# A cross-attention opening reordered: loads, bank emptying, one-hot key rows and the output weight's low halves

**Profile.** The page is one execution under the profiler, slowest core; times in us unless marked ns, Lnnn a source line. Parts: engine busy times, 40 slices in busy tenths (PEclk is TensorE's granted clock), DMA queues, the critical chain, the costliest instruction groups (busy, mean ns, idle before and its releaser), DMA issues. The chain is left out here.

```text
span 1681.0 us, 39957 instructions
## 1 busy us (share of the span) xinstructions
PE 1598.5 (95%) x17296; PEld 1104.8 (66%) x17296; DVE 1159.8 (69%) x1436; ACT 769.6 (46%) x976; POOL 484.0 (29%) x416
## 2 busy tenths in 40 slices
PE   6999999999999999999999999878399999999997
PEld 4666666666666667666666766656157777777775
DVE  6678568568567657657657766577887666766766
ACT  5345336435435445444445435446445444444441
POOL 5423322232232132123122246432143311100133
PEclk9999999999999999999999999988699999999999
DMA  7444243253234234234233234440068566555644
GB/s 250 117 121 115 61 124 89 49 135 96 49 106 109 49 89 126 49 89 117 58 89 101 63 88 130 132 179 4 22 187 276 163 206 204 172 182 170 200 124 118
DMA packets 103209, 202.07 MB, mean 120 GB/s; under 512 B 25771, under 2 KB 27819, under 8 KB 102906
## 3 DMA queue, kind: packets, MB, share of 16 engines
q1 hardware_dynamic: 92314, 169.49, 35.1%
q0 software_dynamic: 10720, 30.02, 6.4%
HBM read 127.36 MB, written 18.90 MB: 87 GB/s over the span
## 5 line engine op out<-in xcount | busy, mean ns | idle before, releaser
L690 DVE TENSOR_REDUCE mx<-sc 128x4 f32<-128x2048 f32 x128 | 293.2, 2291 | 52.9 <-PE sc L941 52.0
L902 PE MATMUL proj<-w_hi,ctx 128*128 128x256 f16 x2048 | 268.5, 274 | 14.1 <-ACT ctx L470 9.1
L518 ACT ACTIVATE stage_w<-sc 128x1024 f32<-128x1024 f32 x256 | 248.3, 1025 | 69.3 <-PE sc L975 68.5
L916 PE MATMUL proj<-ctx,w_hi 128*128 128x512 f16 x1024 | 253.4, 380 | 0.0
L902 PEld LDWEIGHTS proj<-w_hi,ctx 128*128 128x128 f16 x2048 | 190.4, 98 | 64.5 <-issue 36.5
L481 ACT ACTIVATE stage_w<-proj 128x512 f32<-128x512 f32 x128 | 76.4, 597 | 320.2 <-PE proj L902 320.2
L414 POOL TENSOR_TENSOR acc_g<-stage_w 128x1024 f32<-128x1024 f32 x31 | 73.9, 2383 | 430.9 <-ACT stage_w L518 430.8
L710 DVE TENSOR_TENSOR acc_v<-acc_v,stage_w 128x1024 f32<-128x1024 f32 x93 | 115.6, 1243 | 87.2 <-ACT stage_w L518 84.4
L1224 DVE SCALAR_TENSOR_TENSOR w_lo<-stage_w,w_hi 128x2048 f16<-128x2048 f32 x64 | 144.8, 2293 | 34.2 <-ACT w_hi L1218 34.2
L916 PEld LDWEIGHTS proj<-ctx,w_hi 128*128 128x128 f16 x1024 | 91.1, 98 | 113.6 <-issue 18.7
L650 DVE SCALAR_TENSOR_TENSOR k_lo<-proj,k_hi 128x512 f16<-128x512 f32 x128 | 88.0, 688 | 99.6 <-ACT k_hi L490 99.6
(11 more groups left out here) (361 smaller groups left out, 2462.5 us busy)
## 6 DMA issues: line engine op xcount, KB each, us to landing
stage_w<-in_w SPq DMA_DIRECT2D x64, 1024.0 KB, 6.2
ctx_stage<-in_ctxT SPq DMA_DIRECT2D x64, 512.0 KB, 5.1
stage_w<-k_hi SPq DMA_DIRECT2D x256, 128.0 KB, 2.4
stage_w<-k_lo SPq DMA_DIRECT2D x128, 128.0 KB, 2.7
wq_f<-in_wiT POOLq DMA_DIRECT2D x24, 256.0 KB, 3.8
xg<-xbuf POOLq DMA_DIRECT2D x28, 176.0 KB, 4.3
obuf<-o_sb POOLq DMA_DIRECT2D x28, 176.0 KB, 3.5
xbuf<-final SPq DMA_DIRECT2D x17, 256.0 KB
```

What stands on the lines that cost most here:

```text
L518: act.activation(probs[:, u % 4, :], unit_scores(u), ACT.Exp, scale=1.0 / sqrt(HD)).then_inc(e_ready, 1)
L690: dve.tensor_reduce(mx[:, :, kb], sc[:, :, :], AX.X, ALU.max).then_inc(m_read, 1)
L902: last = pe.matmul(out, x_part[:, kb, e, col:col + P], w_part[:, 2, e, wv], start=term == 0 and e == 0, stop=term == 2 and e == EC - 1)
L916: last = pe.matmul(proj[at % 2][:, :], w_part[:, 1, e, P * (g % G):P * (g % G) + P], x_part[:, kb, e, :], start=term == 0 and e == 0, stop ...
```

**Timings so far.**

| | before |
|---|---|
| measured runs | 1681.79, 1685.16, 1686.6 us; median 1685.16 |
| profiled execution | 1682.83 us, span 1681.0 us |
| TensorE busy (matmul) | 1598.5 us, 95% |
| VectorE, ScalarE, GpSimd busy | 1159.8, 769.6, 484.0 us |
| HBM read, written | 127.36 MB, 18.90 MB |

**Reference program.**

```python
Q = (layernorm(x) @ Wq.T).reshape(B, 128, 16, 32)
K = (context @ Wk.T).reshape(B, 2048, 16, 32)
V = (context @ Wv.T).reshape(B, 2048, 16, 32)
attn = softmax(einsum('bqhd,bkhd->bhqk', Q, K) / sqrt(32))
x = x + einsum('bhqk,bkhd->bqhd', attn, V).reshape(B, 128, 512) @ Wo.T
```

**Modification.**

- The sync queue's loads stand in another order: context pieces 4 and 5 ahead of the query weight, 6 and 7 behind it, then the value weight's second half, the output weight, and the other seven batches of x last.
- ScalarE empties value banks between the context splits; VectorE's list is reordered.
- The one-hot rows are no longer made by a memset of 32 rows and four GpSimd products with the identity, but by two memsets and four transfers of one row each, from `k_lo`, whose first four rows hold ones until the first key block is split.
- The output weight's low halves are made behind the first group's maxima, not in the opening. TensorE waits for single halves where it waited for whole sets.

```diff
@@ -225,6 +225,7 @@
         FIRST_USES = 8
         LAST_V = 3 * 8
         LEAD = 1
+        ROWS_SET = 16 * GH
 
         def weight_piece(n):
 
@@ -320,14 +321,16 @@
                 load_ctx(0, 3)
                 load_w(1, ALL_COLS, w_in[1])
                 sp.dma_start(x1[:, 0, :], x[0]).then_inc(x0_in, 16)
-                load_w(0, MORE_COLS, x0_in)
+                load_ctx(0, 4)
+                load_ctx(0, 5)
                 load_w(2, ALL_COLS, w_in[2])
-                for s in range(4, 8):
-                    load_ctx(0, s)
-                sp.dma_start(x1[:, 1:B, :], x[1:B].rearrange("b p d -> p b d")).then_inc(x_in, 16)
+                load_ctx(0, 6)
+                load_ctx(0, 7)
+                load_w(0, MORE_COLS, wo_in)
                 for n, half in enumerate((acc_v, acc_g)):
                     sp.dma_start(half.rearrange("p (c d) -> p c d", c=2),
                                  woT.rearrange("(c p) d -> p c d", p=P)[:, 2 * n:2 * n + 2, :]).then_inc(wo_in, 16)
+                sp.dma_start(x1[:, 1:B, :], x[1:B].rearrange("b p d -> p b d")).then_inc(x_in, 16)
 
                 def body(b, last):
                     if not first_batch(b):
@@ -355,11 +358,11 @@
 
             @block.gpsimd
             def _(gp):
-                gp.memset(ks[QK:P, :, :], 1.0).then_inc(rows_set, 1)
-                gp.wait_ge(rows_set, 1)
+                gp.memset(k_lo[0:GH, :], 1.0).then_inc(rows_set, 1)
+                gp.memset(flat[QK:QKM, 12288:16384], 0.0).then_inc(rows_set, 1)
+                gp.wait_ge(rows_set, 2)
                 for j in range(GH):
-                    gp.tensor_scalar(ks[QK:P, j, :], ks[QK:P, j, :], ident[QK:P, QK + j:QK + j + 1], 0.0,
-                                     ALU.mult, ALU.add).then_inc(rows_set, 1)
+                    gp.dma_start(ks[QK + j:QK + j + 1, j, :], k_lo[j:j + 1, :]).then_inc(first_qs_in, 16)
 
                 def load_weight(n, round_trip):
 
@@ -459,7 +462,7 @@
             @block.scalar
             def _(act):
                 def split_w(i, cols=ALL_COLS):
-                    act.wait_ge(*((x0_in, 32) if cols == MORE_COLS else (w_in[i], 16)))
+                    act.wait_ge(*((wo_in, 48) if cols == MORE_COLS else (w_in[i], 16)))
                     act.activation(w_hi[:, W_ORDER[i], :, cols], w_stage[i][:, :, cols], ACT.Copy, scale=WSCALE).then_inc(w_hi_ready, 1)
 
                 def split_ctx(b, s):
@@ -507,6 +510,8 @@
                 def exp(b, g, u):
                     e = 32 * b + UNITS * g + u
                     act.wait_ge(s_ready, e + 1)
+                    if first_batch(b) and g == 0 and u == 0:
+                        act.wait_ge(w_lo_ready, 4)
                     if not (first_batch(b) and g == 0 and u < 4):
                         act.wait_ge(pv_done, e - 3)
                         k = 4 * g + 16 * b
@@ -542,36 +547,37 @@
                 def split_q(b):
                     act.wait_ge(q_ready, b + 1)
                     if isinstance(b, int) and b == 1:
-                        act.wait_ge(first_qs_in, 192)
+                        act.wait_ge(first_qs_in, ROWS_SET + 192)
                     elif not first_batch(b):
                         act.wait_ge(qs_in, 192 * (b - 1))
                     act.activation(q_hi[:, :, :], misc[:, :].rearrange("p (g t) -> p g t", g=G), ACT.Copy,
                                    scale=1.0 / WSCALE).then_inc(q_split_hi, 1)
 
                 split_w(0, FIRST_COLS)
-                for s in range(4):
-                    split_ctx(0, s)
+                split_ctx(0, 0)
+                split_ctx(0, 1)
+                empty_bank(-1, LAST_V)
+                split_ctx(0, 2)
+                split_ctx(0, 3)
                 split_w(1)
-                empty_bank(-1, LAST_V)
+                empty_bank(-1, LAST_V + 1)
+                empty_bank(-1, LAST_V + 2)
                 std(0)
                 split_ctx(0, 4)
-                empty_bank(-1, LAST_V + 1)
+                empty_bank(-1, LAST_V + 3)
                 split_ctx(0, 5)
+                empty_bank(-1, LAST_V + 4)
+                split_xt(0)
                 split_w(2)
-                empty_bank(-1, LAST_V + 2)
+                empty_bank(-1, LAST_V + 5)
                 split_ctx(0, 6)
-                empty_bank(-1, LAST_V + 3)
                 split_ctx(0, 7)
-                split_xt(0)
+                empty_bank(-1, LAST_V + 6)
                 split_w(0, MORE_COLS)
-                empty_bank(-1, LAST_V + 4)
-                empty_bank(-1, LAST_V + 5)
-                empty_bank(-1, LAST_V + 6)
-                act.wait_ge(wo_in, 32)
+                split_q(0)
                 for n, half in enumerate((acc_v, acc_g)):
                     act.activation(wo_hi[:, 2 * n:2 * n + 2, :], half.rearrange("p (c d) -> p c d", c=2), ACT.Copy,
                                    scale=WSCALE).then_inc(w_hi_ready, 1)
-                split_q(0)
                 empty_bank(-1, LAST_V + 7)
 
                 def body(b, last):
@@ -645,6 +651,8 @@
 
                 def split_k(b, g, kb):
                     dve.wait_ge(proj_act, use_k(b, g, kb) + 1)
+                    if first_batch(b) and g == 0 and kb == 0:
+                        dve.wait_ge(first_qs_in, ROWS_SET)
                     where = USES.index(("k", g or NEXT_K, kb))
                     part = (slice(None), slice(512 * kb, 512 * kb + 512))
                     dve.scalar_tensor_tensor(k_lo[part], proj[where % 2][:, :], 1.0 / WSCALE,
@@ -732,29 +740,30 @@
                 split_w(0, FIRST_COLS)
                 for s in range(4):
                     split_ctx(0, s)
-                split_w(1)
-                dve.wait_ge(x0_in, 32)
+                dve.wait_ge(x0_in, 16)
                 steps.did(dve.bn_stats(st[:, 0, :], x1[:, 0, :]))
                 variance(range(1), steps)
+                split_w(1)
                 dve.wait_ge(std_ready, 1)
                 rsqrt_from_std(dve, steps, rs[:, 0:1], tmp[:, 0:1], var[:, 0:1])
                 normalise(0)
                 split_ctx(0, 4)
                 split_ctx(0, 5)
+                split_k(0, 0, 0)
+                split_xt(0)
                 split_w(2)
+                split_k(0, 0, 1)
                 split_ctx(0, 6)
                 split_ctx(0, 7)
-                split_xt(0)
-                for kb in range(KB - 1):
-                    split_k(0, 0, kb)
-                    if kb == 0:
-                        split_w(0, MORE_COLS, 4)
-                for n, half in enumerate((acc_v, acc_g)):
+                split_k(0, 0, 2)
+                split_q(0)
+                split_w(0, MORE_COLS, 4)
+                split_k(0, 0, 3)
+
+                def split_wo(n, half):
                     dve.wait_ge(w_hi_ready, 4 + n + 1)
                     dve.scalar_tensor_tensor(wo_lo[:, 2 * n:2 * n + 2, :], half.rearrange("p (c d) -> p c d", c=2), WSCALE,
                                              wo_hi[:, 2 * n:2 * n + 2, :], ALU.mult, ALU.subtract).then_inc(w_lo_ready, 1)
-                split_q(0)
-                split_k(0, 0, KB - 1)
 
                 def add_x(b):
                     dve.wait_ge(o_ready, b + 1)
@@ -796,6 +805,9 @@
                                 steps.wait()
                                 dve.tensor_scalar(var[:, 0:B - 1], mv[:, 0:B - 1, 1], EPS, None, ALU.add).then_inc(var_ready, 1)
                         negate_maxima(b, g)
+                        if first and g == 0:
+                            split_wo(0, acc_v)
+                            split_wo(1, acc_g)
                         if last and g == 2:
                             dve.wait_ge(std_ready, 3)
                             rsqrt_from_std(dve, steps, rs2[:, 0:B - 1], tmp[:, 0:B - 1], var[:, 0:B - 1])
@@ -892,6 +904,8 @@
                     kb, col = piece // 4, P * (piece % 4)
                     if c == 0 and term == 0:
                         wait_bank(b, at)
+                        if first_batch(b) and half == 1 and n == 0:
+                            pe.wait_ge(w_lo_ready, 4)
                         if half == NEXT_V:
                             pe.wait_ge(stage_hi if first_uses(b) else stage_lo, 8 * (b + 1) + (n + 1 if first_uses(b) and kb == 0 else 2 * kb + 2))
                     if first_uses(b) and c == 0 and term:
@@ -910,7 +924,9 @@
                     if term == 0:
                         wait_bank(b, at)
                         if g == NEXT_K:
-                            pe.wait_ge(stage_lo, 8 * (b + 1) + 2 * kb + 2)
+                            pe.wait_ge(stage_hi if first_uses(b) else stage_lo, 8 * (b + 1) + 2 * kb + 2)
+                    if first_uses(b):
+                        pe.wait_ge(*((w_hi_ready, 2), (w_lo_ready, 2), (stage_lo, 2 * kb + 2))[term])
                     w_part, x_part = mm_terms(w_hi, w_lo, ctx_hi, ctx_lo)[term]
                     for e in range(EC):
```

(9 more changed lines are left out.)

**Forecast.** TensorE was taken to bound the kernel nearly everywhere: 5.1 us of its opening waits go, about 1 us returns, some 0.5 us more is gained, a lead of about 4.6 us. Forecast 1680.5 us, between 1677 and 1684 us.

**Outcome.** About level: a run takes 0.3% less time than it did.

| | before | after |
|---|---|---|
| median of 17 runs | 1685.16 us (1681.46 to 1689.23) | 1680.08 us (1676.62 to 1682.26) |
| profiled execution | 1682.83 us, span 1681.0 us | 1679.91 us, span 1678.2 us |
| first scores start (from the start of the span) | 41.10 us | 37.11 us |
| last batch's query projection: its last matmul of two high halves starts | 949.4 us | 945.4 us |

The ratio is 0.997, with a 95% interval of 0.9961 to 0.9979: 3.5 to 6.6 us less. In the two profiled executions the opening gives 4.0 us.

The account below looks back on a forecast made before the run.

Parts of the forecast that it names:

- Value banks: the 4.2 us go: Opening, ahead of the first scores: TensorE's 4.2 us of waits for value banks that ScalarE empties late go.
- Low halves: 0.9 us go, about 1 us of new waits comes back: Opening: TensorE's 0.9 us for context low halves go; about 1 us returns at pieces two and three and last key block.
- the two places that the forecast gave for the new wait: Opening: context pieces two and three, behind the first emptying; last key block, needing low halves of pieces six and seven.
- VectorE's splits return to 1.23 us without GpSimd's products: Opening: context splits, three of which took 6.78 us, take 1.23 us each, about 3 us less VectorE work before key splits.
- Half a microsecond more from the first maxima: First maxima, behind the first scores: VectorE's earlier finish of the opening may return some 0.5 us.
- The output weight's low halves cost nothing in their new place: Behind the first maxima: two output-weight splits, each the size of the 1.23 us split, fall into VectorE's free time.
- The way to a slower kernel: Opening: late one-hot rows delay the first key split, output-weight splits the next group; about 1688 us, slower's chance 0.07.
- The lead reaches the end: Steady stage behind the opening: the lead of about 4.6 us, from first scores near 36.5 us, should reach the end.

**Why the prediction held, and which steps of it did not.**

**The main cause.** TensorE had waited 4.2 us in two places for ScalarE to empty a value bank, and in the kernel after that wait is zero. The same 193 matmuls then fit from 10 us into 27.0 instead of 31.0 us: idle time 0.97 instead of 5.07 us, and the first score matmuls at 37.11 instead of 41.10 us. In the kernel before, ScalarE stood waiting ahead of both emptyings, as four rows of its timeline show (start, duration, engine, line, operation, idle before and what ended it):

```profile
16.71 1.91 ACT L463 ACTIVATE w_hi<-stage_w 128x2048 f16<-128x2048 f32 x1 [1.66 <-DMA stage_w<-in_wkT]
...
19.16 1.05 PE L902 MATMUL proj<-w_hi,ctx 128*128 128x256 f16 x8 [1.56 <-ACT stage_w L481]
...
22.40 0.20 ACT L523 ACTIVATE tmp<-var 128x1 f32<-128x1 f32 x1 [1.99 <-DVE var L664]
...
24.56 1.05 PE L902 MATMUL proj<-w_hi,ctx 128*128 128x256 f16 x8 [2.60 <-ACT stage_w L481]
```

ScalarE's list runs in order, so the first bank stood full while ScalarE waited 1.66 us for the key weight, and the second while it waited 1.99 us for VectorE's variance and 0.36 us for the fifth context piece. With banks emptied late and loads in the old order, and everything else left as changed, TensorE's wait was 3.5 us and the first scores came at 40.66 us: 3.55 of the 3.99 us gone. So the gain needs this pair of parts. The two are no sum: with the banks alone put back the first scores came at 38.23 us, with the loads alone at 36.26 us (TensorE's first matmuls began 0.24 us earlier in that run and reached full pace some 1.5 us sooner), as either an earlier piece or an earlier place in the list takes the second wait away. The pair is not shown to be enough by itself. VectorE's new order makes the variance ahead of the key weight's low half, which let ScalarE's square root run at 20.34 us in the run with the banks alone put back, against 22.40 us before; no run undid that order, or TensorE's finer waits.

**Value banks: the 4.2 us go.** The forecast was that ScalarE's earlier emptying and the earlier load of the fifth context piece would take them all. It was right in size and in the place in the list. It overrated the piece: its landing at 22.96 us had ended only 0.36 us of ScalarE's waiting, the 1.99 us for the variance were not named, and with the old loads alone put back the last query projection came 0.1 us later.

**Low halves: 0.9 us go, about 1 us of new waits comes back.** The net was right: TensorE waited 0.9 us for low halves of the context before and 0.9 us after. Of the two places that the forecast gave for the new wait, the first was right: the third value block now waits 0.76 us for the low halves of the third and fourth piece, which ScalarE splits behind the first emptying. The other was not. No wait shows at the last key block.

**VectorE's splits return to 1.23 us without GpSimd's products.** Right: eight splits now take 1.21 to 1.23 us each, where three had taken 6.78 us together. The Trainium skill, "SBUF — State Buffer", section "Who interferes with whom", has a VectorE instruction with two SBUF inputs contend with a GpSimd instruction that reads SBUF, but not with one that only writes it. The trace agrees: during GpSimd's 6.92 us memset a weight split of the same size took 1.23 us, and a context split that began at 12.38 us, during the products, 2.81 us. The forecast put no price of its own on this step, though it named it as a cause of TensorE's waits; it is a small one, as with the products put back the first scores moved by 0.54 us only.

**Half a microsecond more from the first maxima.** This step failed: a term of 0.5 us that came to nothing. The forecast had VectorE, being done earlier with the opening, return it there. The second scores follow the first by 3.77 us in both kernels (44.87 - 41.10 and 40.88 - 37.11). The lead was 3.99 us and not 4.6 us, and the first scores started at 37.11 us and not near 36.5 us.

**The output weight's low halves cost nothing in their new place.** Right: the lead at the second group is 3.99 us. The forecast missed that the move is needed: once the opening is short, the two splits of 1.22 us in their old place delay the first maximum, TensorE waits 2.06 us, and 1.4 us of the lead was lost when they were put back.

**The way to a slower kernel was not taken.** It had the one-hot rows arrive late, behind the loads, and hold back the first key split. GpSimd issued the four row transfers from 8.13 to 10.33 us, and they landed a median 5.2 us after their issue. VectorE's first key split began at 26.97 us, right behind ScalarE's half of it (26.33 to 26.93 us).

**The lead reaches the end.** It is 4.0 us at the last batch's query projection (949.4 against 945.4 us). Behind it the two profiled executions part, at least partly because TensorE's granted clock drops at other moments in each. These rows are of before and after at the same work, the last score products of the first part (the third number from the end is the granted clock):

```profile
1068.00:1070.00 2.00, 2.00 (x20) 1.54 (x24) 2.00 (x4) 1.89 (x3) 1.81 (x3) 0.52 0.27 100
```

```profile
1064.00:1066.00 2.00, 1.71 (x40) 1.43 (x42) 1.70 (x3) 2.00 (x3) 1.79 (x3) 1.00 0.23 80
```

With a granted 0.52 against 1.00 there, the lead grew to 5.25 us; during the expert routing (0.54 granted in the kernel after from 1226 to 1230 us, 0.74 at the same work before) it shrinks to 2.8 us, which is what the two spans differ by. Over 17 runs such drops should average out, and the measured 5.1 us, interval 3.5 to 6.6, holds the 4.0 us. The 1 us between them is inside the scatter and was not settled. The median, 1680.08 us, lies 0.4 us from the forecast 1680.5 us, but the steps of the forecast came to 4.0 us and not 4.6 us, so that closeness is partly luck.

**What to carry to other kernels.**

An engine that empties a bank and also waits for loads or for another engine holds the matmuls up for all of them (here 1.66 us for a weight, 1.99 us for a variance, 0.36 us for a context piece): put each emptying ahead of the next such wait, not behind it, and check it on the row where the consumer waits. Undo parts of a joint change together as well as one by one, since two parts that cure the same wait look worth little alone (here 1.1 us of the lead for the emptying and 0.1 us for the loads, 3.55 us for both). When an opening gets shorter, work that was hidden in it (here 2 x 1.22 us on VectorE) can come onto the path and has to move with it.

**What the runs showed of the hardware.**

The first matmuls of 256 columns run at half pace: groups of four start 0.85 us apart, 0.21 us each, then 0.44 us, 0.11 us each. By 256 columns that is 1.2 and then 2.4 GHz, while the profile's granted clock reads 1.00 in the whole stretch. The change of pace came at another time in each run, though the first matmul started between 8.84 and 9.09 us in all: at 13.1 to 13.4 us in the three kernels with the old load order (the kernel before, and the runs with the loads, and with banks and loads, put back), and at 14.6 to 15.5 us in the four with the new one. With one profiled execution of each, chance and an effect of the order cannot be told apart. TensorE's timelines, of the kernel after and of the run with the old load order:

```profile
13.64 1.06 PE L916 MATMUL proj<-w_lo,ctx 128*128 128x256 f16 x4
14.49 1.08 PE L916 MATMUL proj<-w_hi,ctx 128*128 128x256 f16 x8
```

```profile
13.25 0.60 PE L914 MATMUL proj<-w_lo,ctx 128*128 128x256 f16 x4
13.68 1.04 PE L914 MATMUL proj<-w_hi,ctx 128*128 128x256 f16 x8
```

In the first, slow matmuls run until about 14.6 us, in the second until about 13.1 us. In the kernel before, such a difference should vanish in the wait for the first bank (1.56 us), which no run tests; with the banks emptied early it moved the first scores (36.26 and 37.11 us). The Trainium skill, "TensorE: Matmul & The Clock Gate", section "What's actually happening", calls the idle default 1.2 GHz and the number of slow matmuls at a kernel's start variable from run to run. The rows agree with the first; as each kernel was profiled once, they show a spread between kernels and cannot show the second.

Waits of like length did not always cost TensorE its clock. With banks late and loads in the old order it waited 2.52 us, began again at 19.05 us, and from 20 to 23 us its granted clock was 0.50, which is 1.2 GHz. In the kernel before it waited 1.56 us and then 2.60 us, and the granted clock stayed at 1.00 from 19 to 30 us.
